# First unit of a projection reordered into passes, with a second unit's turn between them and fewer filler turns ahead

**Profiler page.** The page is one execution under the profiler, slowest core; times in us unless marked ns, Lnnn a source line. Parts: engine busy times, 40 slices in busy tenths (PEclk is TensorE's granted clock), DMA queues, the critical chain, the costliest instruction groups (busy, mean ns, idle before and its releaser), DMA issues.

```text
span 975.7 us, 13469 instructions
## 1 busy us (share of the span) xinstructions
PE 961.9 (99%) x4296; PEld 795.0 (81%) x4296; DVE 777.9 (80%) x1290; ACT 629.1 (64%) x1070; POOL 612.4 (63%) x417
## 2 busy tenths in 40 slices
PE   9999999989999999899999999999999999999998
PEld 7888888778788888788888888888888888888887
DVE  6889798768878877798768877878997778778875
ACT  5899977486776877556565555555555556565652
POOL 3335699989999985654357275666993472274250
PEclk9999999999999999999999999999999999999999
DMA  6999976766745865852344224546653233324433
GB/s 175 293 252 283 278 286 225 256 259 212 282 152 206 310 240 176 320 194 87 106 142 135 92 97 174 179 177 241 235 165 115 92 103 132 106 89 149 173 130 129
DMA packets 57878, 181.69 MB, mean 186 GB/s; under 512 B 5968, under 2 KB 5968, under 8 KB 55248
## 3 DMA queue, kind: packets, MB, share of 16 engines
q1 hardware_dynamic: 48592, 155.67, 47.7%
q10 hardware_dynamic: 9216, 25.17, 6.6%
HBM read 136.77 MB, written 44.04 MB: 185 GB/s over the span
## 4 chain that ended last, share of the span: by engine, by line
PE 95%; DVE 2%; POOL 1%; DMA 1%; issue 1%; ACT 1%; POOLq 0%; ACTq 0%; DVEq 0%
PE ps_proj L786 28%; PE ps_proj L787 28%; PE ps_proj L788 28%; PE ps_proj L759 3%; PE ps_proj L761 3%; PE ps_proj L760 3%; PE ps_turn L742 1%; DVE a_lo L958 1%; PE ps_proj L793 1%; DMA u_blocks<-panels 1%; DVE u_blocks L986 1%; POOL a_raw L683 0%; POOL r_sum L706 0%; ACT a_hi L849 0%; DVE a_raw L948 0%
## 5 line engine op out<-in xcount | busy, mean ns | idle before, releaser
L786 PE MATMUL ps_proj<-r_ring,a_hi 128*128 128x512 f32 x1248 | 486.9, 390 | 8.3 <-DVE a_lo L958 8.3
L787 PE MATMUL ps_proj<-r_ring,a_hi 128*128 128x512 f32 x1248 | 486.1, 390 | 0.0
L788 PE MATMUL ps_proj<-r_ring,a_lo 128*128 128x512 f32 x1248 | 486.0, 389 | 0.0
L986 DVE TENSOR_TENSOR u_blocks<-u_blocks,ps_proj 128x512 f32<-128x512 f32 x444 | 292.9, 684 | 124.5 <-PE ps_proj L788 123.9
L849 ACT ACTIVATE a_hi<-a_raw 128x1024 fp32r<-128x1024 f32 x138 | 146.4, 1061 | 267.2 <-PE ps_proj L788 262.4
L706 POOL TENSOR_TENSOR r_sum<-u_blocks 128x512 f32<-128x512 f32 x180 | 247.6, 1393 | 112.1 <-ACT r_ring L871 110.6
L786 PEld LDWEIGHTS ps_proj<-r_ring,a_hi 128*128 128x128 f32 x1248 | 234.6, 188 | 59.2 <-DVE a_lo L958 10.4
L787 PEld LDWEIGHTS ps_proj<-r_ring,a_hi 128*128 128x128 f32 x1248 | 234.7, 188 | 48.6
L788 PEld LDWEIGHTS ps_proj<-r_ring,a_lo 128*128 128x128 f32 x1248 | 234.7, 188 | 48.6
L964 DVE TENSOR_TENSOR r_ring<-ps_turn,r_ring 128x512 fp32r<-128x512 f32 x308 | 197.5, 681 | 1.2 <-ACT r_ring L871 1.1
L958 DVE TENSOR_TENSOR a_lo<-a_raw,a_hi 128x1024 fp32r<-128x1024 f32 x105 | 142.2, 1354 | 24.2 <-ACT a_hi L849 24.0
(11 more groups left out here) (47 smaller groups left out, 600.1 us busy)
## 6 DMA issues: line engine op xcount, KB each, us to landing
a_raw<-panels SPq DMA_DIRECT2D x95, 512.0 KB, 3.6
a_raw<-a_sums SPq DMA_DIRECT2D x64, 512.0 KB, 3.2
u_blocks<-panels SPq DMA_DIRECT2D x33, 512.0 KB, 5.2
y_spill<-a_raw SPq DMA_DIRECT2D x32, 512.0 KB, 4.4
u_blocks<-y_spill SPq DMA_DIRECT2D x16, 1024.0 KB, 7.5
a_sums<-a_raw ACTq DMA_DIRECT2D x20, 512.0 KB, 4.5
a_raw<-x_units SPq DMA_DIRECT2D x32, 256.0 KB, 3.6
out<-u_blocks ACTq DMA_DIRECT2D x32, 256.0 KB, 2.3
```

What stands on the lines that cost most here:

```text
L786: nc.tensor.matmul(bank, hi, u_lo, start=j == 0 and not more, stop=False, skip_group_check=more)
L787: nc.tensor.matmul(bank, hi, u_hi, start=False, stop=False, skip_group_check=more)
L788: last = nc.tensor.matmul(bank, lo, u_hi, start=False, stop=j == QB - 1, skip_group_check=more)
L986: last = nc.vector.tensor_tensor(to, to, ps_hop[e % QB], ALU.add if into[b] > 0 else ALU.subtract)
```

**Old kernel.**

| | before |
|---|---|
| median of 3 runs | 980.44 us (978.44 to 981.64) |
| profiled execution, its own time | 977.5 us |
| its span | 975.7 us |
| TensorE (PE) busy | 961.9 us, 99% of the span |
| VectorE (DVE), ScalarE (ACT), GpSimd (POOL) busy | 80%, 64%, 63% |
| chain that ended last, by engine | PE 95%, DVE 2%, POOL 1%, DMA 1%, issue 1%, ACT 1% |
| idle of PE until the identity was made | 1.5 us |
| idle of PE until the first projection's operands were there | 0.8 us |
| idle of PE in the second stage, until a split block was there | 8.3 us |

**Computes.**

```python
h = jnp.maximum(_layernorm(x, axis=-1), 0.0)
# parts: h, then A h, A^2 h, A^3 h, and the same three once more
parts = [h[..., None], _chebyshev(adj, h, 3), _chebyshev(adj, h, 3)]
x_all = jnp.concatenate(parts, axis=3)
y = jnp.einsum('bnik,iok->bno', x_all, weight)
return x + y
```

**Modification.** Unit 0 is projected in three passes over its four batches (hi by `v_hi`, lo by `v_hi`, hi by `v_lo`), each pass with the waits that it needs itself; the turn of unit 1 stands between the second and the third pass; VectorE splits unit 0's turned block before the weight's lo part; the filler turns are 26.

```diff
-WARM = 40
+WARM = 26
...
+            def project_first():
+
+                for i, (left, right) in enumerate(((ht_hi, v_hi), (ht_lo, v_hi), (ht_hi, v_lo))):
+                    if i == 0:
+                        pe.wait_ge(v_hi_ready, 1)
+                        pe.wait_ge(ht_hi_ready, 1)
+                    elif i == 1:
+                        pe.wait_ge(ht_ready, 1)
+                    else:
+                        turn(1)
+                        pe.wait_ge(v_ready, 1)
+                    for b in range(HB):
+                        last = nc.tensor.matmul(ps_proj[:, b, :], left[0][:, b * P:(b + 1) * P], right,
+                                                start=i == 0, stop=i == 2)
+                        if i == 2:
+                            last.then_inc(projected, 1)
...
             turn(0)
-            pe.wait_ge(v_ready, 1)
-            for u in range(UNITS):
+            project_first()
+            for u in range(1, UNITS):
                 if u + 1 < UNITS:
                     turn(u + 1)
                 project(u)
...
             stats(1)
+            turned_lo(0)
             dve.wait_ge(v_hi_ready, 1)
             nc.vector.tensor_tensor(v_lo, w_raw[:, 0:4 * C], v_hi.bitcast(F32), ALU.subtract).then_inc(v_ready, 1)
-            turned_lo(0)
             inverse_std(0)
             stats(2)
```

**Predicted.** TensorE, busy 99% of the span, was taken to bound the kernel; the first projections' lead of about 1.3 us, kept unchanged to the end, gave 979.1 us, with 977.0 to 981.2 us in 8 of 10 cases.

**Effect.** Change in run time: -0.42%.

| | before | after |
|---|---|---|
| median of 12 executions | 980.94 us (977.06 to 983.17) | 976.13 us (974.13 to 978.13) |
| ratio, 95% interval | | 0.9958 (0.9944 to 0.9972) |
| profiled execution, its own time | 977.5 us | 977.62 us |
| its span | 975.7 us | 975.8 us |
| its mean granted clock | 0.998 | 0.997 |

The kernel became about 4 us faster, and the two traces do not show it: their spans are equal. The profiled execution of before lies 3.4 us under the median of its kernel, that of after 1.5 us over its own. What differs between executions has to be found first.

What follows compares the result with a forecast made beforehand.

Steps and rivals of the forecast that it cites:

- The filler: Identity turns before the first real work: the 14 removed are fast ones, some 0.11 us each, about 1.6 us.
- The head: First projections: unit 2's centring ends near 12.1 us, TensorE idles some 0.7 us, unit 1's first matmul near 12.5, not 13.79.
- The feared fall of the clock in the head: Behind the shorter filler: TensorE at half speed for some 5 us, losing 2.7 us: 981.8 us; slower by over 0.3%: 0.08.
- the head's lead as the only term, "carried unchanged to the end": From the first projections to the end: about 1.3 us (0.13%) gained and kept, as all engines move together.

**Why the prediction was right in the head and wrong in the sum.**

The time moved the forecast way, but further than the forecast range of 977.0 to 981.2 us allowed: 976.13 us for a forecast of 979.1 us. The forecast took 1.3 us off the 980.44 us that three runs of the kernel before had given. The 65 later executions of that kernel have a median of 979.1 us, so about 1.3 us of the distance from 980.44 to 976.13 us lie in that start rather than in the change, as far as the later runs tell. From 979.1 us the same sum would have given 977.8 us, still 1.7 us too high.

**The main cause.** The gain has two parts of about equal size: a head (the stretch up to the first projections) that is 1.4 us shorter, and less time in which TensorE runs at half clock behind its waits in the second stage. Shown by keeping TensorE at work on zeros in three of these waits, in both kernels, which left every execution at a mean clock of 0.999 or 1.000:

| median us | before | after | difference |
|---|---|---|---|
| as they are, same series | 979.16 | 976.05 | 3.11 |
| with zeros in three waits | 974.84 | 973.32 | 1.52 |
| what the zeros took away | 4.32 | 2.73 | 1.59 |

The executions say the same in another way. Over all that were recorded with their clock, the mean granted clock of before (65 executions) was 0.9957 and that of after (24) 0.9972; the difference, 0.0014 of 979 us, is 1.4 us, an estimate of the time that after saves by it. Together with the 1.38 us by which the means differ with the zeros that makes 2.8 us, of a difference of 3.06 us between the means. What the zeros leave of these 3.06 us is 1.38 us; the other 1.7 us went with them (95% interval 0.6 to 2.8, drawn from the executions by resampling). A mean clock of 0.998 was reached by 21 of the 65 and by 14 of the 24; at that clock the median spans were 974.3 and 973.3 us, 1.0 us apart.

**The filler: right, the exact figure by luck.** The filler is the turning of the identity ahead of the first real work. It was forecast that the 14 turns taken away are fast ones, worth 1.6 us; the weight loads of the filler ended 1.57 us earlier. But the moment at which the turns become fast differs between executions: in four traces these loads took 6.33 to 7.13 us with 40 turns, and in four others 4.47 to 5.41 us with 26, so one pair of traces could have shown anything from 0.9 to 2.7 us. The means are 1.8 us apart. With the 26 turns alone, everything else as before, the time fell by a ratio of 0.9974 (0.9957 to 0.9991).

**The head: right.** VectorE's statistics and the centring of unit 2 were forecast to limit the start of unit 1, near 12.5 us; they did, at 12.52 us (13.79 before). TensorE's idle time ahead of that was forecast at 0.7 us and was 0.17 us in one trace of the changed kernel and 0.74 us in the other; the centring set the start in both. With the new order alone and 40 turns the ratio was 1.0002 (0.9985 to 1.002): the passes start 2 us earlier in the changed kernel, but unit 1 does not profit from them, as the chain runs over VectorE. With the 26 turns alone unit 1 started at 12.28 us, as early as with the whole change (12.52 and 12.42 us in its two traces).

**The feared fall of the clock in the head: did not come.** Loss of the fast rate behind the shorter filler was named as the way to a slower kernel. The eight matmuls of the two first passes took 2.09 us in all, so they began about 0.24 us apart; at half clock, later in the same trace, matmuls of this size begin 0.43 us apart.

**The step that failed: the head's lead as the only term, "carried unchanged to the end".** The lead is kept, but the sum put whatever else the second stage might gain or lose at nothing, and so took every later wait of TensorE as a fixed time. These waits have a price that differs between executions: behind the first of them, of 3.6 to 3.8 us, TensorE fell to half clock in all four traces of the two kernels, in one of them only 0.9 us after it had resumed work; behind the second, of 2.0 to 2.2 us, in one of two traces of after and in neither of two of before. One such stretch cost 1.7 us. The row for it stood in the trace of before (granted clock 0.52 and 0.62 from 198 to 202 us), and the three runs gave the sign that the traced execution was a good one: it took 977.5 us where the fastest of them took 978.44. Neither was in the sum. The half clock took 4.3 us of the median of before and 2.7 us of that of after.

The Trainium skill says in "TensorE: Matmul & The Clock Gate", section "HAM oscillation — how this bites in real kernels", that time at half clock costs half of itself. The trace agrees to about 0.2 us: nine matmuls from 256.00 to 259.75 us took 3.75 us, where nine at 0.23 us take 2.1 us, a loss of 1.7 us, and half of 3.75 us is 1.9 us.

**What stays open** is why the changed kernel spends less time at half clock. The second waits were about as long in both kernels, and the length alone does not decide: a wait of 1.98 us kept the clock, one of 2.10 us kept it in one trace and lost it in another, and one of 1.83 us, with the 26 turns alone, lost it. Nor do the traces show where the usual execution of before loses its 4.3 us: 38 of its 65 executions had a mean clock of 0.995 or less (3 of 24 of after), and neither kernel was traced in one of these. The one trace at 0.995, with the 26 turns alone, had half clock behind both waits, and the first cost it 2.7 us. The higher clock was seen in both series of after (means 0.9972 and 0.9971; three series of before had 0.9957 to 0.9958), and by resampling the difference of 0.0014 has a 95% interval of 0.0008 to 0.0021, so chance among the executions alone is unlikely. But the filler alone, with the same lead, gave only 0.9960, and the new order alone 0.9958. Whether it goes with the moment at which the waits come was not settled.

**What to carry to other kernels.**

Ahead of a sum on a small change, compare the traced execution with the median of its kernel and ask what differs: here the traced execution of before, one of its faster ones, lay 3.4 us from the median of 12. A wait of the engine that limits the kernel has to be priced twice, by its length and by the clock behind it. Where differences of 0.2% matter, keeping TensorE at work in its waits takes that price out of both kernels: it made before 4.3 us faster, more than the change itself did in the same series (3.1 us), and left of the comparison the 1.5 us that the change gains in the head.

**What the hardware showed that was not expected.**

- The turns of the identity, always started at 1.52 or 1.53 us, became fast at different moments: 40 of them took 7.22 us in one execution of before, 6.57 us in another, and 26 took 5.75 us and 5.07 us in two executions of after. The profile's granted clock reads 1.00 in that stretch, also where the turns run at about half rate: with the new order and 40 turns, 11 were under way between 4 and 6 us and 20 between 6 and 8 us, both at 1.00. Only the spacing shows it.
- Zeros multiplied into a bank were enough to hold the clock: 21 of 21 executions had a mean of 0.999 or more, though in the traces up to 0.70 us of a filled wait was still idle.
- TensorE's third wait, near 399 us and 1.1 to 2.5 us long in four traces of the two kernels, never cost any clock, while the second, of 2.0 to 2.2 us, did in one of them.
